# A four-direction selective scan on windows: taps loaded as 96 rows and 1 row, the two projections swapped, convolutions in three steps, column folds written to PSUM with the stride

## What was changed

The taps' load becomes two; NFIRST follows. The first-chunk order on SyncE moves three directions' rows behind the first two units. RANK is done before PROJ, and the waits that went with being first move with it. The nine taps of a convolution are done as 3+3+3 and no longer as 2+2+3+2, and the table of steps is packed anew, most pieces a step earlier. The column folds read `hs` in order and write PSUM with a stride of eight elements.

```diff
-MEAN, VAR, CONV_A, CONV_B, PROJ, RANK, GATE_A, GATE_B = range(8)
+MEAN, VAR, CONV_A, CONV_B, RANK, PROJ, GATE_A, GATE_B = range(8)
-TAPS_OF = ((0, 1), (2, 3), (4, 5, 6), (7, 8))
+TAPS_OF = ((0, 1, 2), (3, 4, 5), (6, 7, 8))
 "tensor": {
-        ("dt", 2): (0,), ("prep", CONV_A): (1, 2, 3, 4), ("post", JOIN): (3,), ("dt", 3): (5,), ("post", 0): (6,),
-        ("dt", 4): (8,), ("post", 1): (10,), ("prep", CONV_B): (12, 13, 14, 15), ("dt", 5): (16,),
-        ("prep", PROJ): (18,), ("prep", RANK): (20,), ("dt", 0): (21,), ("dt", 1): (23,),
-        ("prep", GATE_A): (25,), ("prep", GATE_B): (26,), ("prep", MEAN): (27,), ("prep", VAR): (29,), ("post", 2): (30,),
+        ("dt", 2): (0,), ("prep", CONV_A): (1, 2, 3), ("post", JOIN): (3,), ("dt", 3): (5,), ("post", 0): (6,),
+        ("dt", 4): (8,), ("post", 1): (9,), ("prep", CONV_B): (11, 12, 13), ("dt", 5): (15,),
+        ("prep", RANK): (18,), ("prep", PROJ): (19,), ("dt", 0): (20,), ("dt", 1): (22,),
+        ("prep", GATE_A): (24,), ("prep", GATE_B): (25,), ("prep", MEAN): (26,), ("prep", VAR): (28,), ("post", 2): (30,),
...
-(taps, d["taps"]),
+(taps[0:C], d["taps"][0:C]), (taps[C:C + 1], d["taps"][C:C + 1]),
...
-            copy_rows(0, range(K))
+            copy_rows(0, (0,))
             copy_unit(0, 0)
             copy_unit(0, 1)
+            copy_rows(0, (1, 2, 3))
...
                 def fold_into(dst, s, t):
                     src = hs[:, at(c, NS, s) % STATES, t, :]
                     if STEPS[s][0] % 2:
-                        src = src.rearrange("p (w j i) -> p w i j", w=NP, j=PS)
-                        dst = dst.rearrange("p (w i j) -> p w i j", w=NP, j=PS)
+                        src = src.rearrange("p (w j i) -> p w j i", w=NP, j=PS)
+                        dst = dst.rearrange("p (w i j) -> p w j i", w=NP, j=PS)
```

More of the change, by code:

```diff
@@ L86 @@
+        ("dt", 4): (8,), ("post", 1): (9,), ("prep", CONV_B): (11, 12, 13), ("dt", 5): (15,),
+        ("prep", RANK): (18,), ("prep", PROJ): (19,), ("dt", 0): (20,), ("dt", 1): (22,),
+        ("prep", GATE_A): (24,), ("prep", GATE_B): (25,), ("prep", MEAN): (26,), ("prep", VAR): (28,), ("post", 2): (30,),
     },
     "scalar": {
-        ("dt", 2): (1,), ("post", JOIN): (2, 3), ("prep", CONV_A): (5,), ("dt", 3): (6,), ("post", 0): (8,),
-        ("dt", 4): (9,), ("post", 1): (10, 12), ("prep", CONV_B): (16,), ("dt", 5): (17,),
@@ L90 @@
-        ("prep", PROJ): (19, 20), ("prep", RANK): (21,), ("dt", 0): (22,), ("dt", 1): (24,),
-        ("prep", GATE_A): (26,), ("prep", GATE_B): (27,), ("prep", MEAN): (29,), ("prep", VAR): (30,),
+        ("dt", 2): (0,), ("post", JOIN): (2, 3), ("prep", CONV_A): (4,), ("dt", 3): (5,), ("post", 0): (7,),
+        ("dt", 4): (8,), ("post", 1): (10, 11), ("prep", CONV_B): (14,), ("dt", 5): (15,),
+        ("prep", RANK): (18,), ("prep", PROJ): (19, 20), ("dt", 0): (21,), ("dt", 1): (23,),
+        ("prep", GATE_A): (24,), ("prep", GATE_B): (25,), ("prep", MEAN): (27,), ("prep", VAR): (29,),
@@ L92 @@
     },
     "vector": {
-        ("dt", 0): (None,), ("dt", 1): (None,), ("post", 0): (7,), ("post", 1): (11,), ("prep", PROJ): (20,),
-        ("prep", MEAN): (28,), ("post", 2): (31,),
+        ("dt", 0): (None,), ("dt", 1): (None,), ("post", 0): (6,), ("post", 1): (10,), ("prep", PROJ): (19,),
+        ("prep", MEAN): (26,), ("post", 2): (31,),
     },
     "gpsimd": {
-        ("dt", 2): (2, 2, 3, 4), ("prep", CONV_A): (6, 6), ("dt", 3): (7, 7, 8, 9), ("dt", 4): (10, 10, 11, 12),
-        ("post", 1): (13, 14), ("prep", CONV_B): (17, 17), ("dt", 5): (18, 18, 19, 20),
@@ L100 @@
-        ("prep", PROJ): (22,), ("dt", 0): (23, 23, 24, 25), ("dt", 1): (25, 25, 26, 27), ("prep", GATE_A): (28,),
-        ("prep", GATE_B): (29,), ("prep", VAR): (31,),
+        ("dt", 2): (1, 1, 2, 3), ("prep", CONV_A): (5, 5), ("dt", 3): (6, 6, 7, 8), ("dt", 4): (9, 9, 10, 11),
+        ("post", 1): (12, 13), ("prep", CONV_B): (15, 15), ("dt", 5): (16, 16, 17, 18),
+        ("prep", PROJ): (21,), ("dt", 0): (22, 22, 23, 24), ("dt", 1): (24, 24, 25, 26), ("prep", GATE_A): (27,),
+        ("prep", GATE_B): (28,), ("prep", VAR): (30,),
@@ L105 @@
                         key=lambda place: place[0]) for engine, places in STEPS_OF.items()}
-START = [("prep", 0, n) for n in (MEAN, VAR, CONV_A, CONV_B, PROJ, RANK)] + [("dt", 0, 0), ("dt", 0, 1)] + [
+START = [("prep", 0, n) for n in (MEAN, VAR, CONV_A, CONV_B, RANK, PROJ)] + [("dt", 0, 0), ("dt", 0, 1)] + [
     ("prep", 0, GATE_A), ("prep", 0, GATE_B), ("prep", 1, MEAN), ("prep", 1, VAR)]
@@ L225, in space_block @@
         act_silu = lambda i: (7, 11, 18, 22)[i]
-        ACT_HIGH, ACT_MID, ACT_RANK = 12, 13, 14
+        ACT_RANK, ACT_HIGH, ACT_MID = 12, 13, 14
         PA = 22
@@ L242, in space_block @@
         COPIES, ROWS = 4 * 16, 3 * 16
-        NFIRST, NCONST = 5, 12
+        NFIRST, NCONST = 6, 12
         def at(c, per, n):
@@ L286, in _ @@
                              d["x"][c:c + LOAD].rearrange("n c t -> c n t")).then_inc(image_in[c // LOAD], 16)
-            for dst, src in ((gbl[:, :], d["gbl"]), (ident[:, :], d["ident"]), (w_in, d["w_in"]), (taps, d["taps"]),
+            for dst, src in ((gbl[:, :], d["gbl"]), (ident[:, :], d["ident"]), (w_in, d["w_in"]),
+                             (taps[0:C], d["taps"][0:C]), (taps[C:C + 1], d["taps"][C:C + 1]),
                              (conv_row, d["conv_row"])):
@@ L474, in prep @@
                 else:
-                    which = n - PROJ
+                    which = int(n == RANK)
                     take_bank(*((prep_act, at(c, PA, ACT_RANK)) if which else (prep_dve, at(c, PD, DVE_REST))), bank=bank)
-                    if not (c or which):
+                    if which and not c:
                         pe.wait_ge(const_in, 16 * NCONST)
-                    if not which:
+                    if which:
                         pe.wait_ge(prep_pool, at(c, PP, pool_conv(1)))
```

## The computation

```python
xc = silu(conv3x3_depthwise(ln(h) @ in_proj)[:192] + conv_b)
x0 = xc.reshape(Bc, DN, L)                        # by rows
x1 = xc.transpose(0, 1, 3, 2).reshape(Bc, DN, L)  # by columns
xs = stack([x0, x1, x0[:, :, ::-1], x1[:, :, ::-1]], axis=1)
x_dbl = einsum('bkdl,kcd->bkcl', xs, x_proj_w)    # rank part, Bs, Cs
delta = softplus(einsum('bkrl,kdr->bkdl', dts, dt_w) + dt_b)
h = h * exp(delta * A) + (delta * u) * B          # 16 states per channel
y = einsum('bkdn,bkn->bkd', h, C)                 # summed over directions, in row order
```

## Where the time went without the edit

| | |
|---|---|
| median of 3 runs | 1650.27 us (1648.68 to 1650.98) |
| profiled execution, its time / span of the slowest core | 1652.66 us / 1650.9 us |
| VectorE busy | 1417.0 us (86%), nine tenths or more of nearly every slice of the scan |
| PE busy | 1298.6 us (79%), mean granted clock of this core 0.857 |
| GpSimd, ScalarE busy | 1268.7 us (77%), 1005.2 us (61%) |
| first `drive` of the scan | at 101.24 us |
| taps | one transfer, 97 rows, 654.8 KB |

### Profiler output for the unedited kernel

One profiled execution on the slowest core, in us unless ns is written; L12 is line 12 of the kernel. 1 busy time (PEld: TensorE's weight loads), 2 busy tenths in 40 slices (PEclk: granted clock), 3 DMA queues, 4 the chain that ended last, 5 costly groups with the idle time before them and its releaser, 6 DMA issues. The chain is left out here.

```text
span 1650.9 us, 12404 instructions; the slowest of 8 cores (1636.7 to 1650.9 us)
## 1 busy us (share of the span) xinstructions
PE 1298.6 (79%) x3330; PEld 308.8 (19%) x3330; DVE 1417.0 (86%) x1266; ACT 1005.2 (61%) x1703; POOL 1268.7 (77%) x573
## 2 busy tenths in 40 slices
PE   0768878887989688878897898879888876673986
PEld 0211111211122112211221122112211111110432
DVE  1069999999999999999999999999999999934374
ACT  2276666766666567666657666666757565422584
POOL 1349888988988898989898989888988888731352
PEclk9957978897999898988888899889898798875997
DMA  4022121111212121212121212120212121102000
GB/s 113 28 65 51 26 44 48 32 45 31 66 26 51 31 58 34 51 30 55 38 51 26 58 39 51 23 59 10 52 26 58 33 52 26 26 5 55 1 1 20
DMA packets 28528, 65.72 MB, mean 40 GB/s; under 512 B 7685, under 2 KB 12137, under 8 KB 28330
## 3 DMA queue, kind: packets, MB, share of 16 engines
q1 hardware_dynamic: 28458, 64.93, 17.0%
HBM read 8.81 MB, written 2.55 MB: 7 GB/s over the span
## 5 line engine op out<-in xcount | busy, mean ns | idle before, releaser
L850 POOL TENSOR_TENSOR hs<-hs,c_all 128x1536 f32<-128x1536 f32 x256 | 884.2, 3454 | 165.0 <-DVE hs L759 148.8
L759 DVE TENSOR_TENSOR_SCAN hs<-decay,drive 128x1024 f32<-128x1024 f32 (+1 forms) x512 | 867.1, 1733 | 0.8 <-ACT decay L577 0.8
L577 ACT ACTIVATE decay<-dd,a_neg 128x504 f32<-128x504 f32 x768 | 493.4, 706 | 312.7 <-DVE hs L759 260.9
L746 DVE TENSOR_TENSOR drive<-dd,b_bank 128x1024 f32<-128x1024 f32 (+1 forms) x512 | 461.6, 946 | 41.9 <-PE b_bank L409 41.9
L423 PE MATMUL y_a<-hs,fold 128*64 128x512 f32 x1024 | 433.4, 933 | 1.8 <-POOL hs L850 0.9
L423 PE MATMUL y_b<-hs,fold 128*64 128x512 f32 x512 | 216.1, 931 | 0.0
L409 PE MATMUL b_bank<-rows,sel_b 96*128 96x512 bf16 x256 | 107.3, 419 | 106.5 <-DVE drive L746 105.5
L584 ACT ACTIVATE c_all<-c_bank 128x512 f32<-128x512 f32 x256 | 147.6, 577 | 43.0 <-PE c_bank L392 42.9
L392 PE MATMUL c_bank<-rows,sel_b 96*128 96x512 bf16 x256 | 110.0, 430 | 52.5 <-ACT c_all L584 51.7
L464 PE MATMUL work<-pad,w_tap 97*128 97x512 f32 x270 | 140.0, 650 | 12.0 <-ACT stage L648 8.9
L409 PEld LDWEIGHTS b_bank<-rows,sel_b 96*128 96x128 bf16 x256 | 24.8, 97 | 468.5 <-DVE drive L746 319.5
(11 more groups left out here) (182 smaller groups left out, 1142.3 us busy)
## 6 DMA issues: line engine op xcount, KB each, us to landing
dd<-stage SPq DMA_DIRECT2D x192, 256.0 KB, 4.6
rows<-parts SPq DMA_DIRECT2D x96, 32.0 KB, 1.9
image<-in_x SPq DMA_DIRECT2D x4, 384.0 KB, 7.7
act_scratch<-hs SPq DMA_DIRECT2D x1, 1536.0 KB, 9.1
hact<-act_scratch SPq DMA_DIRECT2D x8, 192.0 KB, 2.7
hprep<-act_scratch SPq DMA_DIRECT2D x7, 192.0 KB, 2.4
strips<-field_scratch SPq DMA_DIRECT2D x4, 286.0 KB, 5.5
tokens_out<-tok_out SPq DMA_DIRECT2D x4, 192.0 KB, 2.2
```

What stands on the lines that cost most here:

```text
L577: i = act.activation(dst[:, :, lo:hi], src[:, :, lo:hi], ACT.Exp, scale=a_neg[:, k, t, n:n + 1])
L746: dve.tensor_tensor(drive[:, tiles, :], dd[:, place_no(c, k) % PLACES, tiles, 1, :], b_bank[:, :].rearrange("p (o t) -> p o t", o=1).broad ...
L759: dve.tensor_tensor_scan(dst, dec, drv, 0.0, ALU.mult, ALU.add).then_inc(scan_done, 1)
L850: pool.tensor_tensor(r, r, c_all[:, at(c, NS, s) % CRING, :].rearrange("p (o t) -> p o t", o=1).broadcast_to([128, TILES, T]), ALU.mult).t ...
```

## A guess before measuring

Bounds: the start, where everything waits for constants, and the scan, where VectorE is the limit and only its idle time can be won. 1650 - 18 (start) - 25 (scan) = 1607 us, range 1590 to 1635.

## On the chip

New time over old: 0.9839, so faster.

The kernel took 1626.18 us (median of 4 runs, 1625.25 to 1627.56) against 1649.47 us of the kernel before in the same session: ratio 0.9839, 95% interval 0.9804 to 0.9874, 23.3 us less. The profiled execution had a span of 1623.5 us on its slowest core, core 7. In some executions the four cores of one die are granted less clock than the other four; where a profiled execution shows that, a core of the other die is read.

A forecast was written before the change was run, and what follows sets the result against it.

The forecast's parts named there:

- 18 us at the start: Start, waiting for constants: taps' load as 96 rows spreads, leaving ScalarE's 19.03 us wait the later; 18 us off.
- 25 us in the scan: Scan, VectorE waiting for B from TensorE: cheaper column folds free TensorE and remove 25 of 38.5 us of waits.
- the case of a scan that gains nothing: Column folds in the scan: strided write costs just what the strided read did; start's gain alone remains, about 1632 us.
- a microsecond for units that wait for PROJ's bank: Start: delta units now also wait for PROJ's bank, so 18 us is a microsecond less than ScalarE's wait.
- The price of the strided write: Column folds into PSUM: a strided write costs no more than a plain one; row fold 1.08 us, column fold 2.03.
- what it gives back: Odd scan steps: TensorE regains about a microsecond each, and another where `y_b` is folded too.
- the rival that made the write twice as dear as the read: Column folds: strided write about 4 us for four instructions, time about 1870 us; chance of slower 0.10.

## Afterwards

### Why the prediction held in direction and range, and where it missed

The forecast was 1607 us, made of 18 us at the start and 25 us in the scan; it came out at 1626.18 us. The stated range reached up to 1635 us and so held also the case of a scan that gains nothing: that the time lies in it was earned by the start, and says nothing for the forecast of the scan.

**The start: right, and the main cause of the outcome.** With the taps' load split into 96 rows and 1 row and nothing else the kernel took 1631.13 us against 1649.94 us, 18.8 of the 23.3 us that the whole change gained. VectorE's first `drive` came at 80 us and not at 100. The forecast held back a microsecond for units that wait for PROJ's bank; with the whole change the first `drive` did come a microsecond later than with the load alone (80.4 and 79.4 us, means of eight cores), though no run shows that the bank was the reason. The transfer of 97 rows ran at some 25 GB/s once the rest was in, and SyncE's later issues queued behind it. The DMA view's rate over the first 45 us before, in 40 slices:

```profile
GB/s 0 1 87 222 188 255 220 268 209 125 39 25 25 31 25 25 134 73 25 85 25 25 25 232 139 66 25 111 266 52 25 34 49 182 314 279 330 313 184 38
```

and over the first 30 us after:

```profile
GB/s 0 0 1 30 221 197 197 281 221 287 202 257 222 236 265 283 233 194 229 275 246 317 216 189 181 114 0 0 0 0 205 306 251 279 322 314 246 131 36 8
```

The Trainium skill ("DMA: Bandwidth & Descriptors", Why a DMA increments its semaphore by 16 and not by 1) says that a transfer is split over the largest number of engines up to 16 that divides the slowest dimension of source and destination; for 97 that is one engine and for 96 it is 16. The trace agrees: long stretches at 25 GB/s with 97 rows (from 12 to 15 us the 16 engines were busy for 0.07 of their time, about one engine's share), 181 GB/s or more in every slice from the fifth on with 96, until the constants are in.

**The price of the strided write: right; what it gives back: right at one clock level only.** At 2.4 GHz (granted 1.00) a column fold of four instructions took 1.08 us, as a row fold did, and 2.03 us before; the rival that made the write twice as dear as the read, 1870 us, did not come. At 1.2 GHz (granted 0.50) a row fold took 1.98 us and the old column fold 2.08 us, so there the change gives back a tenth of a microsecond and not one. The Trainium skill ("SBUF — State Buffer", Door 1: The DMA port swizzle) says that each access that crosses to a new 16-byte line pays a penalty, and the old read with its stride of 32 bytes agrees at 2.4 GHz, 2.03 us against 1.08. It also says there that any non-contiguous access to PSUM slows matmuls significantly: the measurement differs, and it decides.

**The scan: the failed step.** It was that the time given back to TensorE by each column step would take 25 of VectorE's 38.5 us of waits for B. From the first to the last `drive` the scan became 4.0 us shorter on core 7. Two things were wrong.

First, the waits were not made by busy folds. With the folds changed and nothing else, the kernel took 1652.89 us, no difference clear of the noise from the 1649.94 us of the kernel before (ratio 1.0001, 0.9967 to 1.0036), and the waits for B were 37.6 us. Most of them stood where TensorE was idle in front of a projection (3.86 us for GpSimd, 3.40 us for VectorE) or of C, with the next B behind it in its order; the folds in those steps were of a row direction. The kernel before shows the same idle time and the same waits, so its trace could have told this beforehand. Its projections over the scan, and then those of the changed kernel (busy us and mean ns, then TensorE's idle time ahead of them):

```profile
L483 PE MATMUL work<-xs,w_proj_a 128*32 128x512 f32 x112 | 26.3, 1030 | 51.1 <-POOL xs L882 27.3 <-DVE yln L778 23.8
```

```profile
L485 PE MATMUL work<-xs,w_proj_a 128*32 128x512 f32 x112 | 14.9, 605 | 0.0
```

In the changed kernel, where the table has moved and swapped the projections, that idle time is gone, and the waits for B on core 2 are 9.4 us where they were 38.2 before. With the old folds put back into the changed kernel they were 19.3 us there, so the rest of the change brought more than half of the fall and the folds the remainder, since the new table puts CONV_B's taps beside column folds. Which part of the rest did it, the swap, the places in the table or the taps in threes, was not separated.

Second, the same table gave back most of what was won. It put VectorE's MEAN and first closing piece into the very step in which TensorE does their matmul; before, they came one step behind. VectorE then stood 12.4 and 6.8 us in front of them, waits that the forecast did not look for though the table was in the diff. With those two pieces one step later both waits were gone and the kernel took 1609.3 us (ratio 0.9752), 17 us less than with the change as it was.

On core 2 the scan was then 24.9 us shorter than before. So a time near the forecast was to be had, though not from the folds alone: the change missed it by two entries of its table. What remains of the waits for B after the change is mostly behind the first three taps of CONV_A: in one chunk these take 5.32 us at a granted clock of 0.50, and VectorE waits 1.97 us behind them. What the lower clock costs in all was not measured by itself.

### What to carry to other kernels

A wait for a busy engine is not always a wait for its work: see at which step each wait stands and whether the engine named was working or was itself blocked in order, before pricing a faster operation there. When engines follow a table, compare for each piece the step of the one who makes it with that of the one who takes it; on the engine that sets the time, a taker in the maker's own step can be late, as two of the three such pieces were here (VectorE's piece of PROJ, in TensorE's step too, made no wait). Price a faster operation at both clock levels. Look at the row count of every load that others queue behind.

### What was not expected of the hardware

- With the column folds alone changed TensorE had less to do and was granted less clock: its work in the scan fell from 1118 to 1016 us and the mean granted clock from 0.86 to 0.80. A B spread went from 417 to 449 ns and a tap's instruction from 640 to 670 ns, so part of the time saved in one operation came back in others. With the old folds put back into the changed kernel the clock went the other way, from 0.79 to 0.85.
- Writing PSUM in steps of eight elements cost nothing against a contiguous write (1.08 us for four instructions in both), while reading SBUF in such steps cost nearly twice (2.03 us) at 2.4 GHz and hardly more at 1.2 GHz (2.08 against 1.98 us).
